# One table of slots and half slots sets the order of all engines; the loop is written out; score and sum matmuls stand next to each other

## The edit

Three tables become one, STEPS, with a key of slot and half slot: "A" stands after the transposes of the head's probabilities, "C" after the projections of the slot, and all engines walk it in the same order. The row normalisation z, the probabilities of layer 3 and POOL's residual sums (xr2, xr4, xr5, xr6) get places of their own; each residual sum now waits for the z that reads the same rows. PE runs the weighted sum of a pair (weigh) at the end of an odd slot and the scores of the next pair at the start of the even slot, ahead of the transposes; the sum goes to the bank of the transposes, and ACT copies it first thing in the next slot. DVE normalises the probabilities of head hd + 1 in slot hd, before the maxima of head hd + 2, where it normalised head hd + 2 after them. The last step of layer 3's attention, proj3, moves to the first slot of the next body. The loop over bodies 3 to 30 is written out.

```diff
-LAST_PLACE = 18
-MID_AT = {1: ("attn_proj",), 3: ("norm_t0",), 6: ("x2_t",), 7: ("self_feat",), 8: ("self_t",), 9: ("gat_kvw", "gat_k"),
-          11: ("gat_q0", "gat_q1"), 12: ("gat_s0",), 13: ("gat_s1",), 14: ("gat_e00", "gat_e01"), 15: ("gat_o0", "gat_e10"),
-          16: ("gat_e11",), 17: ("gat_o1",)}
-BACK_AT = {1: ("norm_t4",), 6: ("norm_t1",), 7: ("lin_q", "lin_k"), 8: ("lin_v", "lin_k_t"), 9: ("lin_q_t", "lin_ctx"),
-           10: ("lin_y",), 11: ("norm_t2",), 12: ("lin_out",), 13: ("norm_t3",), 14: ("q3", "k3"), 15: ("v3", "s3"),
-           16: ("p3_t",), 17: ("o3",), 18: ("proj3",)}
-BACK_FIRST = 6
-
-
-MLP_AT = {4: (("back", "up3_0"), ("mid", "up0"), ("back", "up3_1"), ("back", "down3_0"), ("mid", "up1"), ("mid", "down0"),
-              ("back", "down3_1"), ("mid", "down1")),
-          5: (("back", "up3_2"), ("mid", "up2"), ("back", "up3_3"), ("back", "down3_2"), ("mid", "up3"), ("mid", "down2"),
-              ("back", "down3"), ("mid", "down"))}
+LAST_PLACE = 17
+STEPS = {
+    (1, "A"): (("end", "proj3"), ("mid", "attn_proj")),
+    (2, "A"): (("end", "z4"),),
+    (2, "C"): (("mid", "z0"), ("end", "norm_t4"), ("end", "xr6")),
+    (3, "C"): (("mid", "norm_t0"), ("mid", "xr2")),
+    (4, "C"): (("end", "up3_0"), ("mid", "up0"), ("end", "up3_1"), ("end", "down3_0"), ("mid", "up1"), ("mid", "down0"),
+               ("end", "down3_1"), ("mid", "down1")),
+    (5, "C"): (("end", "up3_2"), ("mid", "up2"), ("end", "up3_3"), ("end", "down3_2"), ("mid", "up3"), ("mid", "down2"),
+               ("end", "down3"), ("back", "stats1"), ("mid", "down")),
+    (6, "A"): (("back", "z1"),),
+    (6, "C"): (("back", "norm_t1"), ("mid", "x2_t"), ("back", "xr4")),
+    (7, "A"): (("back", "lin_q"), ("back", "lin_k")),
+    (7, "C"): (("mid", "self_feat"),),
+    (8, "A"): (("back", "lin_v"), ("back", "lin_k_t")),
+    (8, "C"): (("mid", "self_t"), ("back", "lin_q_t"), ("back", "lin_ctx")),
+    (9, "A"): (("mid", "gat_kvw"), ("mid", "gat_k")),
+    (9, "C"): (("back", "lin_y"),),
+    (10, "A"): (("back", "z2"),),
+    (10, "C"): (("back", "norm_t2"),),
+    (11, "A"): (("mid", "gat_q0"), ("mid", "gat_q1")),
+    (11, "C"): (("back", "lin_out"),),
+    (12, "A"): (("back", "z3"), ("mid", "gat_s0")),
+    (13, "A"): (("back", "norm_t3"), ("mid", "gat_s1"), ("back", "xr5")),
+    (13, "C"): (("back", "q3"), ("back", "k3")),
+    (14, "A"): (("mid", "gat_e00"), ("mid", "gat_e01")),
+    (14, "C"): (("back", "v3"), ("back", "s3")),
+    (15, "A"): (("mid", "gat_o0"), ("mid", "gat_e10"), ("back", "p3_n")),
+    (15, "C"): (("back", "p3_t"),),
+    (16, "A"): (("mid", "gat_e11"),),
+    (16, "C"): (("back", "o3"),),
+    (17, "A"): (("mid", "gat_o1"),),
+}
...
 
         def mid(k, rows_=P):
...
-            with eng.Fori(3, BATCH - 1) as i:
+            for i in range(3, BATCH - 1):
                 body(i, True, True, True, True, True)
...
                 pe.wait_ge(proj_copied, proj_at("qk", pair, i))
                 if pair or later(i):
                     pe.wait_ge(probs_ready, i * HEADS + 2 * pair)
-                if pair > 1 or later(i):
-                    pe.wait_ge(o_copied, i * PAIRS + pair - 1)
                 for tt in range(TT):
                     for h in range(2):
                         r = slice(h * DH, h * DH + DH)
@@ -452,15 +470,14 @@
                 pe.wait_ge(probs_normal, i * HEADS + hd + 1)
                 if hd or later(i):
                     pe.wait_ge(probs_copied, i * HEADS + hd)
+                    pe.wait_ge(o_copied, i * PAIRS + hd // 2)
                 turn(ps_t[:].rearrange("p (a b) -> p a b", a=2), probs[:, hd % 2]).then_inc(probs_turned, 1)
...
-            def weigh(pair, i, pre):
+            def weigh(pair, i):
 
                 grp = pair // 2
                 if pair % 2 == 0:
                     pe.wait_ge(proj_copied, proj_at("v", grp, i))
-                if pair + 1 < PAIRS or pre:
-                    pe.wait_ge(probs_ready, i * HEADS + 2 * pair + 3)
                 pe.wait_ge(probs_copied, i * HEADS + 2 * pair + 2)
...
                 for hd in range(HEADS):
                     if front:
-                        turn_probs(hd, i)
                         if hd % 2 == 0 and hd + 2 < HEADS:
                             scores(hd // 2 + 1, i)
                         elif hd == 14 and pre:
                             scores(0, i + 1)
-                    run_mid(hd + 1)
+                        turn_probs(hd, i)
+                    run_steps(hd + 1, "A")
                     if front:
                         if hd % 2 == 1 and (hd + 3) // 2 < PAIRS:
                             proj("qk", (hd + 3) // 2, i)
-                        if hd == 13 and pre:
-                            proj("qk", 0, i + 1)
-                        if hd == 15 and pre:
-                            proj("v", 0, i + 1)
-                        if hd % 2 == 1:
-                            weigh(hd // 2, i, pre)
                         if hd % 4 == 2 and hd // 4 + 1 < GROUPS:
                             proj("v", hd // 4 + 1, i)
                         if hd == 12 and pre:
                             prelude(i + 1)
-                        if hd == 14 and pre:
-                            proj("qk", 1, i + 1)
-                    if hd + 1 in MLP_AT:
-                        for part, name in MLP_AT[hd + 1]:
-                            if part == "mid" and middle:
-                                mids[name]().then_inc(pe_mid, 1)
-                            if part == "back" and rear_end:
-                                backs_end[name]().then_inc(pe_back, 1)
-                    run_back(hd + 1)
-                for place in range(HEADS + 1, LAST_PLACE + 1):
-                    run_mid(place)
-                    run_back(place)
+                        if hd in (13, 14) and pre:
+                            proj("qk", hd - 13, i + 1)
+                        if hd == 15 and pre:
+                            proj("v", 0, i + 1)
+                    run_steps(hd + 1, "C")
+                    if front and hd % 2 == 1 and hd + 1 < HEADS:
+                        weigh(hd // 2, i)
+                run_steps(LAST_PLACE, "A")
+                if front:
+                    weigh(PAIRS - 1, i)
...
+                if middle:
+                    copy_o(PAIRS - 1, i - 1)
                 for hd in range(HEADS):
                     if front:
+                        if hd % 2 == 0 and hd:
+                            copy_o(hd // 2 - 1, i)
                         copy_probs(hd, i)
                         if hd + 2 < HEADS:
                             exps(hd + 2, i)
...
                 for hd in range(HEADS):
+                    if front and hd + 1 < HEADS:
+                        normalise(hd + 1, i)
+                    elif pre:
+                        normalise(0, i + 1)
                     if front and hd + 2 < HEADS:
                         maxes(hd + 2, i)
                     elif pre:
                         maxes(hd + 2 - HEADS, i + 1)
-                    run_before(hd + 1)
-                    if front and hd + 2 < HEADS:
-                        normalise(hd + 2, i)
-                    elif pre:
-                        normalise(hd + 2 - HEADS, i + 1)
...
             prelude_stats(0)
             prelude_z(0)
             maxes(0, 0)
+            maxes(1, 0)
             normalise(0, 0)
-            maxes(1, 0)
-            normalise(1, 0)
             run_schedule(dve, body)
...
+                def xr2():
+                    pool.wait_ge(dve_mid, D("z0"))
                     pool.wait_ge(rows_in, 16 * b + 16)
                     G.tensor_tensor(resid_mid, per_tile(mod_rows[:, 0, :]), per_tile(row("b2")), ALU.mult).then_inc(pool_mid, 1)
                     pool.wait_ge(pool_mid, PO("gb2"))
...
+                def stats1():
                     rstd(1)
+
+                def xr4():
+                    pool.wait_ge(dve_back, D("z1"))
                     pool.wait_ge(cond_in, 16 * b + 16)
...
                 def lin_out():
                     rstd(3)
+
+                def xr5():
+                    pool.wait_ge(dve_back, D("z3"))
                     G.tensor_tensor(resid_back[:], x_back[:], per_tile(row("proj_b3")), ALU.add).then_inc(pool_back, 1)
 
                 def proj3():
                     rstd(4)
+
+                def xr6():
+                    pool.wait_ge(dve_back, D("z4"))
```

More of the change, by code:

```diff
@@ L230, in build @@
         ps_b = ctx.enter_context(nc.psum_tensor("ps_b", [P, 2, 512], F32))
-        ps_o = ps_s[:, 0, 0:TOK]
+        ps_o = ps_t[:, 0:TOK]
         def mid(k, rows_=P):
@@ L278, in later, with run_steps @@
             return not isinstance(i, int) or i > 0
[L280 to L283, removed]
+        def run_steps(place, position, mids, backs, ends):
+            parts = {"mid": mids, "back": backs, "end": ends}
+            for part, name in STEPS.get((place, position), ()):
+                if name in parts[part]:
```

(92 more changed lines are left out.)

## The computation

```python
# layer 0: transformer block, 16 heads of 64, modulated by the condition
x = x + g_msa * attention(modulate(layernorm(x)), W_qkv, W_out, b_out)   # softmax over 256 keys, 16 heads
x = x + g_mlp * ff(modulate(layernorm(x)), W1, b1, W2, b2)               # 256 -> 1024 -> gelu -> 256
# layer 1: graph attention over the first 20 nodes, 16 heads of 16, two directions of the adjacency
self_feat = concat(x, q) @ W_self.T + b_self
x = x + relu(self_feat + gat(0) + gat(1))
# layer 2: linear attention, softmax of q over features and of k over tokens
y = q @ (k.T @ v); h = layernorm(y) * (1 + scale) + shift
x = x + gate * (silu(h) @ out_W + out_b)
# layer 3: block with one head of 256 and an MLP, rmsnorm and a scale and shift by the condition
x = x + (softmax(Q K.T / 16) @ V) @ proj_w + proj_b
x = x + gelu(film(rmsnorm(x)) @ mlp_w1 + mlp_b1) @ mlp_w2 + mlp_b2
```

## Baseline

| | |
|---|---|
| median of 3 runs | 4612.52 us (4604.87 to 4619.98) |
| the profiled execution | 4600.96 us, span 4598.8 us |
| PE busy | 4130.8 us (90%) |
| DVE, ACT, POOL busy | 2305.8 us (50%), 2073.6 us (45%), 559.6 us (12%) |
| from 2000 to 2139 us (one body): PE busy, PE clock granted | 127.24 us, 0.96 |
| mean of one max of scores (L1060), of one z on DVE (L1068, one half) | 681 ns, 413 ns |
| PE waited for DVE's z of mid and back (L1037, L1039), in all | 94.5 + 12.6 us, 164.3 us |

### Its profile

The page is one execution under the profiler, slowest core; times in us unless marked ns, Lnnn a source line. Parts: engine busy times, 40 slices in busy tenths (PEclk is TensorE's granted clock), DMA queues, the critical chain, the costliest instruction groups (busy, mean ns, idle before and its releaser), DMA issues.

```text
span 4598.8 us, 67013 instructions
## 1 busy us (share of the span) xinstructions
PE 4130.8 (90%) x22492; PEld 3357.0 (73%) x22492; DVE 2305.8 (50%) x5516; ACT 2073.6 (45%) x5255; POOL 559.6 (12%) x806
## 2 busy tenths in 40 slices
PE   6888999999999999899999998999998989999876
PEld 5677777777777777777777777777777777777764
DVE  3455445554445454546454455554455554455541
ACT  3444444444444444444444444444444444444422
POOL 0011111101111011111011111011111011110110
PEclk9999999999999999999999999999999999999997
DMA  4000000000000000000000000000000000000000
GB/s 168 12 7 12 14 13 10 11 6 13 13 12 11 10 7 13 13 10 13 10 7 13 13 10 13 4 12 13 13 10 13 4 13 13 13 10 10 5 10 6
DMA packets 33333, 67.53 MB, mean 15 GB/s; under 512 B 4192, under 2 KB 12384, under 8 KB 32384
## 3 DMA queue, kind: packets, MB, share of 16 engines
q1 hardware_dynamic: 33152, 65.81, 4.6%
HBM read 57.31 MB, written 8.49 MB: 14 GB/s over the span
## 4 chain that ended last, share of the span: by engine, by line
PE 57%; issue 23%; DVE 12%; ACT 5%; POOL 2%; DVEq 0%; DMA 0%; POOLq 0%; SPq 0%; ACTq 0%
PE ps_b L400 7%; PE ps_p L431 6%; PE ps_m L392 5%; PE ps_b L409 5%; PE ps_p L392 5%; PE ps_b L392 4%; PE ps_m L400 4%; PE ps_m L409 4%; PE ps_s L468 3%; PE ps_m L561 3%; PE ps_t L384 3%; PE ps_s L447 2%; DVE tmp L1037 2%; ACT probs L775 2%; PE ps_b L384 2%
## 5 line engine op out<-in xcount | busy, mean ns | idle before, releaser
L775 ACT ACTIVATE probs<-ps_s,neg_max 128x256 f32<-128x256 f32 x1024 | 476.0, 471 | 681.1 <-DVE neg_max L1060 680.6
L1060 DVE TENSOR_REDUCE neg_max<-ps_s 128x2 f32<-128x512 f32 x512 | 348.7, 681 | 612.4 <-PE ps_s L447 537.0
L781 ACT ACTIVATE probs_t<-ps_t 128x512 f32<-128x512 f32 x512 | 304.9, 596 | 492.6 <-PE ps_t L384 491.8
L431 PE MATMUL ps_p<-ha,w_wqkv 128*128 128x256 f32 x2048 | 513.8, 396 | 6.1 <-ACT ha L758 2.8
L431 PEld LDWEIGHTS ps_p<-ha,w_wqkv 128*128 128x128 f32 x2048 | 390.6, 201 | 62.8 <-ACT v L770 10.5
L1068 DVE TENSOR_SCALAR probs<-probs,row_rec 128x256 f32<-128x256 f32 x1024 | 380.2, 413 | 18.0
L1065 DVE RECIPROCAL row_rec<-row_sum 128x2 f32<-128x2 f32 x512 | 83.7, 163 | 515.5 <-ACT probs L775 515.5
L384 PE MATMUL ps_t<-masks,probs 128*128 128x128 f32 x2048 | 333.2, 289 | 0.8 <-DVE probs L1068 0.8
L447 PE MATMUL ps_s<-qk 64*128 64x256 f32 x2048 | 290.4, 402 | 33.0 <-ACT o_t L787 31.9
L384 PEld LDWEIGHTS ps_t<-masks,probs 128*128 128x128 f32 x2048 | 266.6, 150 | 49.1 <-issue 21.4
L384 PE MATMUL ps_b<-masks,tmp_back 128*128 128x128 f32 x768 | 138.4, 309 | 181.8 <-DVE tmp_back L1039 164.3
(11 more groups left out here) (197 smaller groups left out, 7257.5 us busy)
## 6 DMA issues: line engine op xcount, KB each, us to landing
adj<-in_adj SPq DMA_DIRECT2D x32, 440.0 KB, 4.2
xa<-in_x SPq DMA_DIRECT2D x32, 256.0 KB, 2.6
mod_rows<-mod_rows_scratch SPq DMA_DIRECT2D x32, 256.0 KB, 3.6
out<-tmp_back SPq DMA_DIRECT2D x32, 256.0 KB, 2.1
w_w<-in_w SPq DMA_DIRECT2D x4, 1024.0 KB, 10.7
g_msa<-mod_rows_scratch SPq DMA_DIRECT2D x32, 128.0 KB, 2.9
cond_row<-in_cond SPq DMA_DIRECT2D x32, 128.0 KB, 3.3
tmp<-in_w_mod SPq DMA_DIRECT2D x13, 256.0 KB, 2.7
```

The lines of the kernel that those rows point to most:

```text
L431: last = mm(bank_p[:, c, :], w["wqkv"][:, kk, c * INNER + k * P:c * INNER + k * P + P], ha[:, kk, :], start=(kk == 0), stop=(kk == 1))
L775: last = go(probs[:, hd % 2, tt, :], ps_s[:, hd % 2, tt * TOK:(tt + 1) * TOK], ACT.Exp, bias=neg_max[:, hd % 4, tt:tt + 1], accum_out=row_ ...
L781: go(probs_t[:, hd % 2], ps_t[:].rearrange("p (a b) -> p a b", a=2), ACT.Copy).then_inc(probs_copied, 1)
L1060: V.tensor_reduce(neg_max[:, hd % 4, :], ps_s[:, hd % 2, :].rearrange("p (a b) -> p a b", a=2), AX.X, ALU.max, negate=True).then_inc(max_r ...
```

## Expected

TensorE was taken as the bound, busy 127 of about 139 us a body. Savings of 4 us in waits, 1 in shape changes and 1.5 in slowed matmuls made 6.5 us a body, about 200 us: 4420 us, range 4320 to 4530.

## On the chip

About level: a run takes 0.27% more time than it did.

The changed kernel took 4626.09 us (median of 9 runs, 4618.35 to 4632.14) against 4612.76 us before (9 runs, 4604.87 to 4620.84): a ratio of 1.0027, 95% interval 1.0017 to 1.0038. The forecast was 4420 us, with a range of 4320 to 4530 us.

A forecast was written before the change was run, and what follows sets the result against it.

The forecast's parts named there:

- The old waits go: TensorE's waits in a body: 4.73 us for z of layer 3 and 0.93 us before its projection go, among others.
- The new waits: TensorE, one body: about 2.6 us before norm_t4, 1.7 before norm_t1, 1.9 before norm_t2; 7.7 us with small ones, not 11.8.
- Slowed matmuls: TensorE's matmuls behind stalls: shorter stalls save perhaps 1.5 us a body of those slowed to 0.99 and 1.11 us from 0.66.
- Sums next to scores: TensorE's weighted sums placed beside scores: fewer shape changes save about 1 us in a body.
- Written-out code is free: Bodies 3 to 30 without the loop: no cost, as a written-out stretch took 92.27 us and a loop one 91.99 us.
- The prediction's way to a loss: All bodies written out: instruction fetching starves TensorE 10 us a body, giving about 4720 us; chance of slower 0.08.
- the disturbed z: z on VectorE beside GpSimd's residual sum: 2.68 us, about 0.75 us undisturbed; the change removes the disturbance.

## Review

### Why the prediction was wrong

**What the outcome comes from.** The forecast was a gain of some 190 us; the kernel became 13 us slower, because the new order of the engines makes as many waits of TensorE as it removes. The change is two effects that cancel. Letting GpSimd's four residual sums wait for VectorE's normalisation z of the same rows is worth 99 us: put alone into the kernel before, it gave 4511.9 us against 4610.9 us. The rest of the change, the new order, then costs 114 us: from 4511.9 to 4626.1 us. With the new order but without the residual sums' wait the kernel took 4814.6 us, 204 us more than before; so the two parts do not simply add. Much of the loss can be taken back in the table alone: with three of its entries (z4, norm_t2 and norm_t3) moved by a half slot to a slot, and all else as changed, the kernel took 4425.4 us. In the trace the new order has 12.97 us of waits of TensorE in a body, against 10.5 us with the residual sums' wait alone and about 11.8 us before. How the 114 us divide between the table, the place of the scores and VectorE's earlier normalisation was not tried; the trace gives the place of the scores one wait, 1.1 us of a body.

**The old waits go: right.** The four waits named (4.73, 2.87, 1.24 and 0.93 us of one body) are all gone from the trace after.

**The new waits: this is the term that failed.** The prediction put the waits of a new body at 7.7 us; they are 12.97 us. The three it named, for VectorE's normalisations, were nearly right: 2.6, 1.7 and 1.9 us forecast before the transposes norm_t4, norm_t1 and norm_t2, 2.34, 2.33 and 2.53 us measured, 1.0 us more in sum. But it followed only VectorE's order, and left 1.5 us for all else. The waits for ScalarE are 2.75 us before q3 (the query projection of layer 3), 1.72 us before the fourth up projection of layer 3's MLP and 1.30 us before a pair's scores: 5.8 us in a body, 4.3 us more than was left for them; only the second stood in the same place before, with 0.46 us. ScalarE is busy only 45% of the span. It is late because it works in order. Before q3 and before the scores, a scaling or a copy stands behind exponentials that wait for maxima, and these stand on VectorE behind other steps: in the case of q3 ScalarE sat idle 2.10 us with the transposed rows ready in PSUM. Before the up projection, the gelu stands behind two table loads of 1.28 us and a head's exponentials. That chain takes 4.24 us before and after; the scores (1.06 us) that TensorE did meanwhile now come ahead of it.

**Slowed matmuls: this term failed too.** The prediction gave back 1.5 us of a body, since the longest waits became shorter. The mean granted clock from 514 to 4014 us was 0.959 before and 0.963 after, which is at most 0.6 us of a body of 140 us. Waits of 2.34, 2.53 and 2.75 us still each had slowed matmuls behind them, as those of 4.73 and 2.87 us had. So of the 6.5 us a body that were forecast, 5.3 us went in waits (1.2 us more, where 4.1 us less was forecast). From sums next to scores and faster matmuls together came 0.6 us (TensorE's busy time fell by 20.5 us over 32 bodies), where 2.5 us were forecast. The body came out 0.6 us longer and not 6.5 us shorter.

**Sums next to scores: right in kind.** In the body before, sum, transposes and scores with what they added to the groups behind took 2.76 us by their starts, and after 2.57 us: 0.19 us less. For each of 8 pairs that would be 1.5 us, where 1 us was forecast; but TensorE's busy time fell by only 0.6 us a body for this and the clock together, so the size is open between the two. The Trainium skill, "TensorEngine Tiling (Array Packing)", section Key Properties, says that changing the tiling mode drains TensorE; the trace agrees, with the group behind a sum or scores starting its successor 0.06 to 0.10 us later than elsewhere.

**Written-out code is free: right.** With the loop over bodies 3 to 30 restored the changed kernel took 4630.2 us against 4626.1 us. The prediction's way to a loss, TensorE starved by the fetching of instructions, was not what happened.

**The size of the residual sums' part was never put in the sum by itself.** The prediction spoke of "the disturbed z" as one wait. It is worth 99 us in the old order and 189 us in the new one, where without it z4 and z0 stand one behind the other beside GpSimd's sums (2.56 and 2.70 us) and z1 meets them too (2.15 us).

### What to carry to other kernels

When the order of several in-order engines is changed, follow each value that TensorE will wait for through every engine to where it is made, and count what stands ahead of it on each: a lightly loaded engine (here 45% busy) made 5.8 of 13 us of waits, since its instructions stood behind others that waited or behind table loads. A step moved earlier can just move the wait to the next value made by the same chain: moving the normalisation z4 alone turned a wait of 2.34 us into two of 2.28 us together. Change one entry at a time and look at the trace, and take out what is cheap and sure first: one wait that keeps GpSimd off VectorE's elementwise work on SBUF gave 2.2% with no order changed.

### What the runs showed of the hardware

**The same waits at two speeds.** In one kernel (the changed one with the normalisation z4 put earlier) bodies with 12.93 us of waits each took 136.9 us at a granted clock of 0.99 or 140.1 us at about 0.96. With only the transpose norm_t2 put later, and waits of 12.8 us in all, a body took 136.5 us, and the wait of 2.34 us before norm_t4 was followed by transposes of 0.66 us; in the changed kernel the same wait of 2.34 us was followed by transposes of 1.07 us and sums of 1.98 us instead of 1.08 us, TensorE being at 1.2 and not 2.4 GHz for part of them. So a wait's length alone does not tell what the clock will do. The Trainium skill, "TensorE: Matmul & The Clock Gate", section What's actually happening, says that the gate sets the clock by how busy the engine was lately and knows two levels; the trace agrees on the levels, with groups at nearly twice their time (1.98 against 1.08 us), and shows 3.2 us a body hanging on it, which is 2.3% of the time.

**GpSimd against VectorE.** A z of two instructions on SBUF took 0.61 to 0.74 us alone, 1.5 to 1.7 us with one of GpSimd's sums of some 1.3 us beside it, and 2.1 to 2.7 us with two sums in a row. In the changed kernel z0 began at 2039.52 us, the sum for z4's rows ran from 2039.68 to 2041.06 us, and z0 ended at 2041.21 us; a residual sum that waits for its own z still meets the next one. A maximum of scores in PSUM took 0.68 to 0.69 us beside such a sum, as without it. An operation with two SBUF operands (L1164) took 1.26 us beside GpSimd's sum and 0.83 us elsewhere, one with a PSUM and an SBUF operand (L1161) 0.82 us in both cases. The Trainium skill, "SBUF — State Buffer", section SBUF: two separate sides, says that the two engines take one port pair by an exclusive lock for a whole instruction, and that VectorE wants it in its two-port modes and with two SBUF inputs; the trace agrees, since z0 above ended only 0.15 us after the whole of the sum, and the operations that read PSUM are not touched.

**Table loads on ScalarE.** Going from gelu to exponentials and back, ScalarE has a table load of 1.28 us each time, in both kernels; two of them stand in the 4.24 us from a copy of probabilities to the gelu that TensorE waits for.
